# State-space scan with experts: the entry into the scan reordered on four engines

### Which function is being tuned?

```python
x_dbl = jnp.einsum('ke,bel->bkl', x_proj_w, u)
dt_lo, Bm, Cm = x_dbl[:, :DR], x_dbl[:, DR:DR + DS], x_dbl[:, DR + DS:]
delta = jax.nn.softplus(jnp.einsum('er,brl->bel', dt_proj_w, dt_lo) + dt_proj_b[None, :, None])
def step(state, xs):
    d_t, B_t, C_t, u_t = xs
    state = state * jnp.exp(d_t[..., None] * A) + (d_t * u_t)[..., None] * B_t[:, None, :]
    return (state, jnp.einsum('ben,bn->be', state, C_t))
_, ys = jax.lax.scan(step, state0, xs)
y = (jnp.moveaxis(ys, 0, -1) + D[None, :, None] * u) * jax.nn.silu(z)
...
return x + shared + routed        # after the layer was added to x and normalised
```

### What was edited?

- VectorE makes the diagonals of steps 0 and 1 before it adds the last batch's logarithm and makes its du; it no longer copies du of batch 3, and all scans stand in the loop.
- ScalarE copies all four tiles of du of batch 3, copies its tiles of batch 2 ahead of the last logarithm, and makes the products of step 1 ahead of the copies of batch 3.
- SyncE loads C rows 0 to 3 once du of batch 2 is turned, and rows from 4 on once that of batch 3 is.
- The waits for `du_t` follow.

```diff
--- before.py
+++ after.py
@@ -348,8 +348,10 @@
                 sp.dma_start(cm_dram[b], x_dbl[C_AT:C_AT + DS, b]).then_inc(s["cm_stored"], 16)
             sp.wait_ge(s["cm_stored"], 16 * B)
 
-            sp.wait_ge(s["dut_ready"], NT)
+            sp.wait_ge(s["dut_ready"], LT * (B - 1))
             for k in range(STEPS):
+                if k == CROWS // 2:
+                    sp.wait_ge(s["dut_ready"], NT)
                 if k >= CROWS:
                     sp.wait_ge(s["weighed"], 2 * (k - CROWS + 1))
                 sp.dma_start(cb[:, k % CROWS], cm_dram[k // DS, k % DS].unsqueeze(0).to_broadcast([P, L])).then_inc(
@@ -687,7 +689,7 @@
                 act.activation(one_e[:, b % 2], one_e[:, b % 2], ACT.Ln).then_inc(s["ln_made"], 1)
 
             def copy_du(b):
-                for lt in range(0, LT, 2):
+                for lt in range(0, LT, 2 if b < B - 1 else 1):
                     t = b * LT + lt
                     act.wait_ge(s["dut_ready"], t + 1)
                     act.copy(du_t[:, t], ps[:, TURN_BANK[b][lt]]).then_inc(s["dut_copied_a"], 1)
@@ -711,8 +713,8 @@
             copy_du(1)
             exponential(3)
             logarithm(2)
+            copy_du(2)
             logarithm(3)
-            copy_du(2)
 
             act.wait_ge(s["nega_made"], 2)
 
@@ -729,8 +731,11 @@
 
             def turned_products(k):
 
-                act.wait_ge(s["dut_copied_v"], 2 * (k // DS + 1))
-                act.wait_ge(s["dut_copied_a"], 2 * (k // DS + 1))
+                if k // DS < B - 1:
+                    act.wait_ge(s["dut_copied_v"], 2 * (k // DS + 1))
+                    act.wait_ge(s["dut_copied_a"], 2 * (k // DS + 1))
+                else:
+                    act.wait_ge(s["dut_copied_a"], 2 * (B - 1) + LT)
                 if k < 2:
                     act.wait_ge(s["dut_ready"], LT * (k + 1))
                 since(act, s["dbu_ready"], EC * (k - 1))
@@ -758,9 +763,9 @@
 
             turned_products(0)
             decays(0)
+            turned_products(1)
             act.wait_ge(s["cm_stored"], 16 * B)
             copy_du(3)
-            turned_products(1)
             for k in range(1, STEPS):
                 decays(k)
                 if k + 1 < STEPS:
@@ -1009,12 +1014,9 @@
             one_and_lost(3)
             less_lost(3)
             copy_du(2)
-            add_logarithm(3)
-            delta_u(3)
+            dve.wait_ge(s["relu_less"], B)
             for half in range(2):
                 dve.memset(decay[:, half, :, 0:1], 0.0).then_inc(s["decay_zeroed"], 1)
-            dve.wait_ge(s["decay_zeroed"], 2)
-            dve.wait_ge(s["cm_stored"], 16 * B)
 
             def scans(k):
                 half = k % 2
@@ -1039,12 +1041,12 @@
                                   ALU.mult, ALU.mult, accum_out=unused[:]).then_inc(s["dbut_made_v"], 1)
 
             turned_product(0)
-            scans(0)
-            copy_du(3)
             turned_product(1)
+            add_logarithm(3)
+            delta_u(3)
+            dve.wait_ge(s["decay_zeroed"], 2)
             for k in range(STEPS):
-                if k >= 1:
-                    scans(k)
+                scans(k)
                 if k + 2 < STEPS:
                     turned_product(k + 2)
 
@@ -1495,7 +1497,10 @@
             def products(k, ecs):
                 pe.wait_ge(s["dbut_made_v"], k + 1)
                 pe.wait_ge(s["dbut_made_a"], len(A_TILES) * (k + 1))
-                pe.wait_ge(s["dut_copied_v"], 2 * (k // DS + 1))
+                if k // DS < B - 1:
+                    pe.wait_ge(s["dut_copied_v"], 2 * (k // DS + 1))
+                else:
+                    pe.wait_ge(s["dut_copied_a"], 2 * (B - 1) + LT)
                 for ec in ecs:
                     since(pe, s["state_ready"], EC * (k - 1) + ec + 1)
                     for lt in A_TILES:
@@ -1507,8 +1512,7 @@
 
                 pe.wait_ge(s["dskip_made"], EC * (b + 1))
                 if b == 0:
-                    pe.wait_ge(s["dut_copied_a"], NT // 2)
-                    pe.wait_ge(s["dut_copied_v"], NT // 2)
+                    pe.wait_ge(s["dut_copied_a"], 2 * (B - 1) + LT)
                 for lt in range(LT):
                     since(pe, s["y_drained"], LT * (b - 1) + lt + 1)
                     for ec in range(EC):
```

### What does the profiler show before the change?

The page is one execution under the profiler, slowest core; times in us unless marked ns, Lnnn a source line. Parts: engine busy times, 40 slices in busy tenths (PEclk is TensorE's granted clock), DMA queues, the critical chain, the costliest instruction groups (busy, mean ns, idle before and its releaser), DMA issues.

```text
span 894.1 us, 16093 instructions
## 1 busy us (share of the span) xinstructions
PE 787.2 (88%) x4388; PEld 590.8 (66%) x4389; DVE 662.9 (74%) x858; ACT 554.2 (62%) x927; POOL 558.4 (62%) x345
## 2 busy tenths in 40 slices
PE   6944489999999988998689999999999999989992
PEld 3613378888888878887568768886555555555651
DVE  4979889999999998999586657735654665655551
ACT  3786499999999999996242522033554555455541
POOL 8465099999999999997825560022335555444532
PEclk9975699999999999999899999999999999999997
DMA  6010031121231112201220112258467797868863
GB/s 180 1 54 0 11 127 53 60 59 48 60 142 60 60 42 101 60 25 48 95 94 1 47 68 75 83 201 364 91 169 220 175 244 175 230 167 217 179 141 47
DMA packets 35384, 95.57 MB, mean 107 GB/s; under 512 B 7760, under 2 KB 8272, under 8 KB 32000
## 3 DMA queue, kind: packets, MB, share of 16 engines
q1 hardware_dynamic: 23360, 65.50, 21.2%
q0 software_dynamic: 11968, 29.37, 15.4%
HBM read 122.24 MB, written 21.36 MB: 161 GB/s over the span
## 4 chain that ended last, share of the span: by engine, by line
PE 42%; DVE 22%; issue 9%; POOL 8%; DMA 7%; SPq 6%; ACT 4%; DVEq 0%; ACTq 0%; POOLq 0%
DVE r L1026 12%; PE ps L1403 6%; PE ps L1405 6%; PE ps L1404 6%; PE ps L1502 5%; POOL r L511 5%; PE ps L1526 5%; PE ps L1740 4%; DVE r L936 4%; PE ps L1721 4%; DMA out<-sg,ids 3%; DMA out<-sb_sb,ids 3%; PE ps L1503 3%; SPq L388 2%; SPq L386 2%
## 5 line engine op out<-in xcount | busy, mean ns | idle before, releaser
L511 POOL TENSOR_TENSOR r<-r,mem 128x1024 f32<-128x1024 f32 x126 | 295.2, 2381 | 38.1 <-DMA mem<-cm_rows 34.5
L1026 DVE TENSOR_TENSOR_SCAN r<-r,ps 128x1024 f32<-128x1024 f32 x128 | 286.9, 2277 | 14.3 <-issue 10.2
L727 ACT ACTIVATE r<-mem,nega 128x511 f32<-128x511 f32 x256 | 167.0, 711 | 1.1 <-DVE r L1026 1.1
L1502 PE MATMUL ps<-ident,mem 128*128 128x128 f32 x768 | 130.2, 279 | 35.7 <-DVE r L1026 23.0
L1526 PE MATMUL ps<-ident,r 128*128 128x128 f32 x1024 | 132.6, 273 | 1.2 <-POOL r L511 1.0
L739 ACT ACTIVATE mem<-mem,b_turned 128x512 f32<-128x512 f32 x192 | 124.6, 712 | 9.8 <-PE ps L1503 9.1
L1502 PEld LDWEIGHTS ps<-ident,mem 128*128 128x128 f32 x768 | 87.2, 142 | 61.1 <-issue 58.2
L1526 PEld LDWEIGHTS ps<-ident,r 128*128 128x128 f32 x1024 | 115.8, 141 | 2.0 <-POOL r L511 1.5
L1503 PE MATMUL ps<-mem 128*128 128x128 f32 x512 | 99.7, 277 | 0.0
L1740 PE MATMUL ps<-mem 128*128 x188 | 92.0, 614 | 2.4 <-ACT mem L889 2.3
L1403 PE MATMUL ps<-split 128*128 128x512 f32 x216 | 87.3, 404 | 5.3 <-DVE split L1100 2.3
(11 more groups left out here) (202 smaller groups left out, 1321.9 us busy)
## 6 DMA issues: line engine op xcount, KB each, us to landing
r<-in_r_up SPq DMA_DIRECT2D x47, 1024.0 KB
mem<-in_r_down SPq DMA_DIRECT2D x47, 512.0 KB
mem<-cm_rows SPq DMA_DIRECT2D x64, 256.0 KB, 3.2
mem<-in_r_b SPq DMA_DIRECT2D x4, 2048.0 KB, 11.0
out<-acc POOLq DMA_DIRECT2D x17, 256.0 KB, 3.2
r<-in_x SPq DMA_DIRECT2D x4, 1024.0 KB, 4.9
xn_scratch<-r SPq DMA_DIRECT2D x16, 256.0 KB, 2.7
mem<-in_ctx_t SPq DMA_DIRECT2D x4, 512.0 KB, 6.6
```

The lines of the kernel that those rows point to most:

```text
L511: pool.tensor_tensor(state[:, k % 2, ec:ec + 2], state[:, k % 2, ec:ec + 2], c, ALU.mult).then_inc(s["weighed"], 1)
L727: act.activation(decay[:, k % 2, ec, 1:L], delta[:, b, ec, 1:L], ACT.Exp, scale=nega[:, ec, n:n + 1]).then_inc(s["decay_ready"], 1)
L1026: dve.tensor_tensor_scan(state[:, half, ec:ec + 2].rearrange("p e l -> p (e l)"), decay[:, half, ec:ec + 2].rearrange("p e l -> p (e l)"), ...
L1502: pe.transpose(ps[:, ec, lt * P:(lt + 1) * P], dbu_t[:, k % 2, lt, ec * P:(ec + 1) * P], ident[:])
```

### How long did it take before?

| | |
|---|---|
| median of 3 runs | 895.69 us |
| lowest to highest | 894.7 to 895.73 us |
| the profiled execution's own time | 896.06 us |
| its span in the profile | 894.1 us |
| VectorE busy | 662.9 us (74%) |
| ScalarE busy | 554.2 us (62%) |
| TensorE matmuls busy | 787.2 us (88%) |
| GpSimd busy | 558.4 us (62%) |
| the 128 scans (line 1026) | 286.9 us, the first starts at 106.3 us, the last at 417.4 us |

### Faster or slower?

The edit saved 0.59% of the run time.

The changed kernel takes 891.24 us (median of 6 runs, 889.48 to 893.16), the kernel before 895.2 us beside it (6 runs, 894.05 to 898.27). The ratio is 0.9941, 95% interval 0.9915 to 0.9967: faster, by 3.0 to 7.6 us of 895.2, less than 1%. (A limit of 2% would call the two kernels the same.) The profiled execution took 893.16 us (before 896.06), its span is 891.4 us (before 894.1).

The account below looks back on a forecast made before the run. The prediction took the scan's entry to be bound by a chain over VectorE, TensorE and ScalarE. With scan 1 3.6 to 4.7 us sooner and everything later following, 895.7 less 4.2 gave 891.5 us, range 890.3 to 893.6.

Parts of the forecast that it names:

- Scan 0: Entry of the scan: early diagonals let TensorE make first products under add and du; start 104.0 us rather than 106.28.
- Scan 1: Second scan at the entry: start at 109.0 to 110.1 us instead of 113.70, 3.6 to 4.7 us sooner.
- the turn of du of the last batch: TensorE before the scans: start at 104.1 us instead of 107.6, taking 1.9 us at high clock, 3.7 at low.
- the four copies: ScalarE's copies of du of batch 3: end at 107 to 108.4 us, half of the 2.54 us of decays following.
- Scan 2: Third scan at the entry: keeps its 6.4 us distance, since seeding of the sums and first sum still stand between.
- strongest counter-case: Scan entry: TensorE's clock stays low longer, ScalarE and step 1's products fall behind; 898 us; chance of slower 0.04.
- The C rows: Loads of C rows at the scan entry: come early enough and add nothing by themselves.
- everything later moves with the scans: After the scan entry: all later work is released by the scans and moves with them, 4.2 us less.

### Why the total came close although two steps of the prediction missed

**The main cause.** The kernel became faster because TensorE makes the products of the first scan step while VectorE is still at the last softplus batch. It can do so only since VectorE makes the diagonals first (each a 128x128 matrix of B that a product needs, 0.35 us of VectorE's time). TensorE is then free for the turn of the last batch's du at 103.69 instead of 107.60 us, and ScalarE's copies and products, and the scans, follow. With everything changed but the diagonals put back behind du, the kernel took 895.48 us against 897.53 for the kernel before (ratio 0.9995, 0.9966 to 1.0024; the times alone would allow 3 us). In its trace, the only one of it, the last pair of scans started 320.36 us after VectorE's last subtraction of the softplus, an event ahead of the change; in the kernel before it was 320.22. With the diagonals early it is 317.13 to 317.25 us in three traces, at the same low clock of TensorE ahead of scan 2. The path gains 3.0 to 3.1 us.

**Scan 0, forecast at 104.0 instead of 106.28 us.** Right, a little pessimistic: 103.55. The products of step 0 took 4.5 us at the low clock, from 98.99, wholly under the 2.29 us of adding the logarithm and the 2.29 of making du. VectorE then scanned without a wait.

**Scan 1, forecast at 109.0 to 110.1 instead of 113.70.** It came at 108.17, ahead of the range. The earliest start that the forecast allowed, 109.0, was set by VectorE's own work: scan 0 and one more diagonal, 5.0 us from 104.0. Scan 0 began 0.45 us sooner than that, and scan 1 followed it after 4.62 us, with a diagonal of 0.32 us between them. ScalarE was ready in time: the turn of du of the last batch started 0.4 us sooner than assumed and took 2.12 us, so the four copies ended at 106.65 and not at 107 to 108.4. The term was 5.5 us and not 3.6 to 4.7. The move of two copies to ScalarE has a share in it: with VectorE copying them again scan 1 was 1.19 us later.

**Scan 2, forecast to keep its 6.4 us behind scan 1.** This step failed. The distance was 8.43 us, so that the gain fell from 5.5 us at scan 1 to 3.5 at scan 2. The forecast took the distance over because the seed of the sums and the first sum still stand between the two scans. They do, but they took longer, and the way to them no longer starts at scan 1: TensorE waits for ScalarE. These are TensorE's rows of the kernel before, step 2's products, seed and first sum:

```profile
116.13 0.52 PE L1502 MATMUL ps<-ident,mem 128*128 128x128 f32 x3 [1.47 <-DVE r L1026]
...
117.26 1.91 PE L1515 MATMUL ps<-ident,acc 128*128 128x128 f32 x16
...
119.01 1.04 PE L1526 MATMUL ps<-ident,r 128*128 128x128 f32 x8
```

In the changed kernel the same rows start at 111.01, 113.17 and 115.47 us, and scan 2 at 116.60. The distance splits so, against the kernel before: TensorE starts the products of step 2 at 2.84 instead of 2.43 us after scan 1 (ScalarE, with four copies and products behind one another, delivers last: 1.62 us of idle TensorE), the first half of these products takes 2.16 instead of 1.13, the seed until the sum 2.30 instead of 1.75, the rest 1.13 as before. That is 0.41 + 1.03 + 0.55 = 1.99 of the 1.99 us. The last two terms, 1.6 us, are TensorE's clock, at 0.5 from 111 to 114 us. The forecast's strongest counter-case named the same two causes, a clock that stays low for longer and a ScalarE that falls behind, and put the kernel at 898 us. Both came in a smaller form, a fall for about 3 us and 0.41 us of waiting, and cost 2 us.

**That the low clock costs these 1.6 us** is shown from two sides. With 12 turns of a constant put into TensorE's idle stretch ahead of the products of step 2 the clock stayed at 1.0 in two traces of two, the distance was 6.70 and 7.05 us, and the last scans started 1.4 to 1.9 us sooner. And with the C rows late, which changes no part of this path, one trace of two happened to keep the clock: the same 6.70 us and the same gain. The Trainium skill, "TensorE: Matmul & The Clock Gate", section "What's actually happening", says that the gate follows how busy the array has been and is not tied to the program, so that one kernel can meet its steps at other places in another run; that two traces of one kernel differ here agrees with it. The traces also show where it met the steps. Counted from the last subtraction of the softplus, the higher level began at 8.36 us in the trace with late rows that kept it, and at 9.60 us in the other; in the changed kernel, which lost it each time, at 9.20 to 9.33. With the 12 turns it began at 8.75 and at 9.62 us. So the second of these is the one that tells: the level began as late as where it was lost without the turns, and it was kept. The first might have kept it anyway.

**The C rows, forecast to add nothing.** Right: with the first rows loaded only after the last batch's turn, GpSimd's first weighing started at 109.08 instead of 105.98 us, and with the clock low in both kernels the last scans moved by no more than 0.3 us (317.38 for 317.13 to 317.25).

**That everything later moves with the scans.** It holds through the scans, with a small loss: from scan 2 to the last pair it took 295.4 us instead of 295.0, in one more stop of VectorE of some 0.3 us that the profile puts down to "issue" and whose cause stays open. Behind the scans the time varies from execution to execution by more than the change is worth: from the last pair to the end 474.9 to 482.1 us over the eleven traces of all variants, with 478.9 and 474.9 for the kernel before and 477.0 to 479.5 for the changed one.

**The sum.** Forecast 4.2 us and 891.5; timed 891.24, 4.0 us below the 895.2 beside it, by the ratio 5.3 (3.0 to 7.6). The total came out close in part by luck: two steps missed in opposite directions, 1.3 us too little gain at scan 1 (4.2 for 5.5), and 2.0 us lost again before scan 2. The traces account for 3.1 us, at the edge of the timed interval; the rest of the timed gain, 0.9 to 2.2 us, is not traced to a cause. Two more kernels that keep the early diagonals were timed, one with the C rows late and one with the idle stretch filled, and they lean the same way: 5.6 us each by their ratios of 0.9938, where their traces show 2.8 to 4.9. Whether the part behind the scans is really some 2 us shorter on average, or the clock falls less often in runs without a profile, was not settled; the tails of the traces are too few and too scattered to show it.

### What carries over to other kernels?

Where a stage is entered through a chain over several engines, look for the small instruction (here a diagonal of 0.35 us) that stands behind long work of its engine and holds another engine's whole first job; here the gain was gone without moving it ahead. A distance between two events that is carried over from the old trace holds only if the engines between them come to it in the same state: check who arrives last, and at which clock. When single executions scatter by several us in a part that the change doesn't touch, measure from an event ahead of the change to one behind it: here three traces of one kernel agree to 0.12 us so, where their tails differ by 2.5 us. And one trace is not enough where the clock may fall: two traces of the kernel with late rows differ by 2.0 us by it.

### What did the runs show of the hardware that was not expected?

TensorE's clock fell to 0.5 in the changed kernel at 111 us after two short idle stretches, 0.79 us and 1.62 us, between 107 and 111 us; the kernel before was idle for 2.73 us (109.5 to 112.2) and again for 1.47 us (114.7 to 116.1) and kept the higher level in both of its traces. So the length of the last idle stretch alone doesn't tell whether the clock falls. Where the higher level began differs too: 12.1 and 12.3 us after the last subtraction of the softplus in the kernel before, 9.2 to 9.3 in the changed one. Which of the two decides stays open.

Turns of 128x128 tiles ran at either clock. The 16 turns of du of batch 2 took 3.67 us, all of them at 0.50, while in the kernel before the 16 of batch 3, right behind the products of step 0 (three turns and one ordinary matmul for each of four banks), took 1.91 us at the higher one; and with 12 turns of a constant put into the changed kernel's idle stretch, with nothing else among them, the clock stayed up in two traces of two. The Trainium skill, "TensorE: Matmul & The Clock Gate", section "PE-mode transpose", says that turns do not bring the array to its full clock. The stretch of batch 2 agrees (0.50 throughout); the turns of batch 3 ran at the full clock all the same, and what the fill did speaks against turns that count for nothing. So does the stage of the scans: from 120 to 410 us 28 of the 32 matmuls of each step are turns, TensorE was busy for 265.0 of the 290 us, and the granted clock was 1.00. Since four ordinary matmuls stand in each step, these runs don't part the two further.
